# Both bias products first, then the first and third weights in turn, in a mixture of experts

### What is the reference?

```python
logits = xf @ gate_w + gate_b
scores = softmax(logits)
top_vals, top_idx = top_k(scores, 2)
cw = (one_hot(top_idx, 16) * top_vals[..., None]).sum(axis=1)
h = einsum('td,edh->teh', xf, w1) + b1
g = einsum('td,edh->teh', xf, w3) + b3
a = silu(h) * g
y = einsum('teh,ehd,te->td', a, w2, cw) + cw @ b2
```

### What was edited?

Both bias products of a tile now stand one behind the other. Then, for each half of the features, the product with the first weights is followed by that with the third weights. The inner values of the tile before are turned ahead of all of these, and no longer between z1 and z3. The waits for the two PSUM banks are taken together. Scalar, vector and GpSimd engines keep their lists.

```diff
--- before.py
+++ after.py
@@ -1563,13 +1563,19 @@
                 last = nc.tensor.transpose(x_bank[:, m * 128:(m + 1) * 128], xg[:, x.j, m * 128:(m + 1) * 128], ident)
             last.then_inc(xg_turned, 1)
 
-        def up(x, e, a, dst, done):
-            b = 0 if a == 0 else INTER
-            nc.tensor.matmul(dst, which[:, x.t:x.t + 1].to_broadcast([3 * E_, 128]), parts48[:, b:b + INTER], start=True, stop=False)
-            for m in range(DC):
-                last = nc.tensor.matmul(dst, xgT[:, x.k, m, :], weight(e, 128, a + m * INTER, INTER),
-                                        start=False, stop=m == DC - 1)
-            last.then_inc(done, 1)
+        def biases(x):
+
+            for k, dst in enumerate((z1_bank[x.b], z3_bank[x.b])):
+                nc.tensor.matmul(dst, which[:, x.t:x.t + 1].to_broadcast([3 * E_, 128]), parts48[:, k * INTER:(k + 1) * INTER],
+                                 start=True, stop=False)
+
+        def up(x, e, m):
+            z1 = nc.tensor.matmul(z1_bank[x.b], xgT[:, x.k, m, :], weight(e, 128, m * INTER, INTER), start=False, stop=m == DC - 1)
+            if m == DC - 1:
+                z1.then_inc(z1_done, 1)
+            z3 = nc.tensor.matmul(z3_bank[x.b], xgT[:, x.k, m, :], weight(e, 128, W3 + m * INTER, INTER), start=False, stop=m == DC - 1)
+            if m == DC - 1:
+                z3.then_inc(z3_done, 1)
 
         def turn_a(x):
 
@@ -1595,15 +1601,15 @@
 
         def tile(x):
             e = expert(x.t)
-            pe.wait_ge(xgT_ready, x.t + 1)
-            if x.has(2):
-                pe.wait_ge(silu_done, x.t - 1)
-            up(x, e, 0, z1_bank[x.b], z1_done)
             if x.before():
                 turn_a(x.before())
             if x.has(2):
+                pe.wait_ge(silu_done, x.t - 1)
                 pe.wait_ge(a_ready, x.t - 1)
-            up(x, e, W3, z3_bank[x.b], z3_done)
+            biases(x)
+            pe.wait_ge(xgT_ready, x.t + 1)
+            for m in range(DC):
+                up(x, e, m)
             if x.after():
                 turn(x.after())
             if x.before():
```

### Where does the old version spend its time?

One profiled execution on the slowest core, in us unless ns is written; L12 is line 12 of the kernel. 1 busy time (PEld: TensorE's weight loads), 2 busy tenths in 40 slices (PEclk: granted clock), 3 DMA queues, 4 the chain that ended last, 5 costly groups with the idle time before them and its releaser, 6 DMA issues. The chain is left out here.

```text
span 1542.0 us, 28323 instructions
## 1 busy us (share of the span) xinstructions
PE 1416.3 (92%) x10917; PEld 1006.2 (65%) x10917; DVE 734.9 (48%) x2010; ACT 574.6 (37%) x1221; POOL 431.5 (28%) x300
## 2 busy tenths in 40 slices
PE   3289889999999999999999999999889889999996
PEld 2266657766776777677667767766666656666664
DVE  3115365566566556656656565665444441222221
ACT  0033352455246245524634452463233223333332
POOL 0006042023303412340332234033100124554543
PEclk7689989999999999999999999999999999999998
DMA  8301010001001000100100010000008223333332
GB/s 288 136 1 47 1 47 1 2 9 55 1 10 55 1 2 9 55 1 10 33 23 1 9 55 1 10 9 1 2 9 326 89 86 49 54 50 56 49 56 31
DMA packets 31630, 66.63 MB, mean 43 GB/s; under 512 B 13031, under 2 KB 24439, under 8 KB 28124
## 3 DMA queue, kind: packets, MB, share of 16 engines
q1 hardware_dynamic: 18374, 51.09, 9.9%
q0 software_dynamic: 11328, 13.42, 5.5%
q10 hardware_dynamic: 1798, 0.32, 0.1%
HBM read 53.30 MB, written 12.11 MB: 42 GB/s over the span
## 5 line engine op out<-in xcount | busy, mean ns | idle before, releaser
L622 ACT ACTIVATE we<-bank 128x288 f32<-128x288 f32 (+3 forms) x352 | 165.5, 513 | 250.0 <-PE bank L862 91.0
L596 POOL TENSOR_TENSOR var<-var,const 100x36 f32<-100x36 f32 x32 | 202.1, 6314 | 60.0 <-DVE we L1243 58.6
L784 PE MATMUL bank<-xTB,we 128*128 128x288 f32 x704 | 199.8, 420 | 11.8 <-DVE big L1292 7.3
L784 PEld LDWEIGHTS bank<-xTB,we 128*128 128x128 f32 x704 | 128.4, 194 | 61.8 <-issue 20.2
L1570 PE MATMUL bank<-we,big 128*128 x408 | 148.0, 485 | 0.0
L862 PE MATMUL bank<-we 128*128 128x288 f32 x512 | 134.1, 414 | 1.7 <-ACT we L622 1.7
L784 PE MATMUL bank<-big,we 128*128 128x288 f32 x512 | 125.5, 406 | 0.0
L874 PE MATMUL bank<-we 128*101 128x512 f32 x256 | 120.7, 601 | 0.3
L784 PE MATMUL bank<-we 128*128 128x288 f32 x448 | 115.1, 413 | 4.5 <-DVE load L1096 3.9
L1272 DVE SCALAR_TENSOR_TENSOR big<-bank,const,zb 128x288 f32<-128x288 f32 x128 | 66.2, 518 | 102.0 <-PE bank L818 98.9
L1532 POOL DMA_INDIRECT out<-w_out,slot x51 | 81.0, 1587 | 119.6 <-ACT w_out L1648 109.7
(11 more groups left out here) (175 smaller groups left out, 2182.6 us busy)
## 6 DMA issues: line engine op xcount, KB each, us to landing
we<-in_we SPq DMA_DIRECT2D x1, 11968.0 KB, 33.0
we<-in_patches_t SPq DMA_DIRECT2D x8, 864.0 KB, 5.4
we<-in_patches SPq DMA_DIRECT2D x8, 864.0 KB, 8.1
we<-in_we SPq DMA_DIRECT2D x1, 3264.0 KB, 13.3
we<-in_w_qkv SPq DMA_DIRECT2D x1, 3072.0 KB
token_x<-xg SPq DMA_DIRECT2D x8, 288.0 KB, 2.9
out<-big SPq DMA_DIRECT2D x8, 288.0 KB, 2.9
we<-in_we SPq DMA_DIRECT2D x1, 2176.0 KB, 12.5
```

The lines of the kernel that those rows point to most:

```text
L596: nc.gpsimd.tensor_tensor(var[:, 2, :], var[:, 1, :], minus[0:SP2, 0:L], ALU.pow).then_inc(mix_rstd.sem, 1)
L622: nc.scalar.activation(dst, src, ACT.Identity, **kw).then_inc(sem.sem, 1)
L784: last = nc.tensor.matmul(dst, weight[0:n, k, cols], x[0:n, k, :], start=k == 0, stop=k == chunks - 1)
```

### How long did it take before?

| | before |
|---|---|
| median of 3 runs | 1542.39 us (1540.63 to 1543.84) |
| the profiled execution's own time | 1543.84 us |
| its span | 1542.0 us |
| TensorE busy over the span | 1416.3 us (92%) |
| TensorE busy, 1300 to 1380 us (experts) | 80.00 us of 80.00 |
| ScalarE, VectorE, GpSimd busy in the same stretch | 26.61, 16.71, 40.48 us |
| granted TensorE clock in the same stretch | 1.00 |
| z1 and z3 weight products (L1570) | 408 instructions, 148.0 us, 485 ns each |
| their bias products (L1568) | 102 instructions, 32.7 us, 320 ns each |
| results (L1592) | 306 instructions, 74.7 us, 380 ns each |

### What happened to the run time?

| | before | after |
|---|---|---|
| median of 12 runs each | 1541.1 us (1533.42 to 1544.42) | 1548.27 us (1546.37 to 1551.43) |
| the profiled execution's span | 1542.0 us | 1544.6 us |
| first turn of rows to start of the last down product | 1267.51 to 1528.92: 261.41 us | 1261.51 to 1531.78: 270.27 us |
| distance between two tiles | 5.11 us | 5.28 us |
| TensorE busy, 1300 to 1380 us | 80.00 us | 76.84 us |

What follows compares the result with a forecast made beforehand. The prediction took TensorE to bound the 51 experts' tiles, at 5.11 us each. A stall of 0.38 us less a saving of 0.20 us, times 51, gave +9 us: 1550 us, range 1541 to 1558.

Steps and rivals of the forecast that it cites:

- The stall: Ahead of each tile's down product, TensorE waits for ScalarE's copy and an exposed weight load: 0.35 to 0.4 us.
- an exposed weight load: Between the end of ScalarE's copy and the down product in each tile: about 0.15 us.
- The saving: In each tile's bias and weight groups on TensorE: one break fewer, 0.1 to 0.25 us, put at 0.2 us.
- VectorE was not in the way: VectorE's multiplication ends about 1.8 us after z1, in time for the turn of inner values some 2.5 us after z1.
- such a kernel at 1531 us: In the experts' tiles, copy just in time, joined group saves 0.22 us a tile: 1531 us; chance of faster 0.14.

### Why was the prediction right in its time, and what was off in it?

**The main cause.** The kernel became slower (1548.27 against 1541.1 us) because in every tile TensorE waits, ahead of the down product, for ScalarE's copy of the turned inner values, and that copy stands behind tanh in ScalarE's fixed order. With the products of z1 and z3 alternated, z1 is done, and tanh starts, later against the moment at which TensorE wants the copy. The wait costs 0.46 to 0.47 us a tile, more than the 0.30 us that the change saves on TensorE by putting the two bias products side by side. Shown: with the copy put ahead of tanh and TensorE's list left as changed, the distance between tiles fell from 5.28 to 4.82 us, the experts' stage from 270.27 to 246.50 us, and the kernel took 1525.07 us, where the kernel before took 1539.17 us. With the alternation undone and ScalarE's list left alone, the distance was 4.81 us and the kernel took 1526.36 us. The Trainium skill, Perfetto Trace Analysis (Optimization Strategy), says that the same gap repeating on the engine that should be full can mean that SBUF or PSUM ran short. Here it did not: the gap went with no buffer added, by the order of ScalarE's list alone.

**The stall was forecast, by its chain.** The prediction took from the trace of before that tanh starts 0.20 us after z1, that the copy starts 0.36 us later and takes 0.48 us, and that TensorE would want the result about 0.8 us after z1. All four are in the trace of after: 1401.17, 1401.37, 1401.73, an end at 1402.21, and 0.81 us from z1 to where the down product would have begun (1401.17 to 1401.98). It put the stall at 0.38 us, of which about 0.15 us was to be an exposed weight load, an estimate with no row beside it. The gap is 0.38 us, but what fills it is other: 0.23 us until the copy ends, 0.14 us from there to the first weight load (1402.35), and 0.01 us to the first product. On top of it the group of down products takes 1.39 us instead of the 1.30 us that it takes without the stall. Its first load starts 0.01 us ahead of its product instead of 0.11 us, which fits, though no run varied that by itself. So this term was 0.09 us too small. The Trainium skill, TensorE: Matmul & The Clock Gate (Part 1, Architectural detail), calls ScalarE a strict first-in, first-out engine and says that TensorE can pull weight loads ahead of products in flight. The trace agrees on both: the copy's input was turned at 1398.47 us, and the copy still waited behind tanh until 1401.73 us; and the down product's first load starts 0.11 us ahead of its product where nothing stalls.

**The saving was sized too low.** The prediction gave 0.1 to 0.25 us, and took 0.2 us, for one break fewer between biases and weight products. With the biases paired and the order of all else kept, the distance fell from 5.11 to 4.81 us: 0.30 us, and the kernel from 1539.17 to 1523.66 us. The step that failed is that it looked for the saving inside the bias's own 0.25 us and one restart. A lone bias between the turn of the inner values and z3 delays in three places: the turn ahead of it takes 0.42 us instead of 0.33 us, the bias itself takes 0.25 us where it adds 0.14 us in a pair, and the four product instructions behind it take 1.29 us instead of 1.19 us.

**The two misses cancel, and that is luck.** Forecast: a stall of 0.38 us less a saving of 0.20 us, +0.18 us a tile, 9 us in all. Measured: +0.47 - 0.30 = +0.17 us a tile, 8.9 us over the stage, 7.2 us by the medians. The predicted 1550 us lies 1.7 us from the 1548.27 us measured because nearly the same 0.1 us is missing from both terms. Some of the closeness is in the sum as well: 51 times 0.18 us on the 1542.39 us given for the kernel before makes 1551.6 us and not 1550 us, which is 3.3 us from the measured time. Had the stall not come, the error in the saving would have shown: the prediction put such a kernel at 1531 us, 11 us less than before. With the copy ahead of tanh, or with the alternation undone, it took 1525.07 and 1526.36 us, 14.1 and 12.8 us less than the 1539.17 us of the kernel before, and the stage was 14.9 and 15.3 us shorter.

**VectorE was not in the way**, as forecast. The prediction had its multiplication end 1.8 us after z1 and the turn of the inner values start 2.5 us after z1; in the changed kernel the multiplication ends 1.84 us after z1 (1401.17 to 1403.01), and the turn starts 2.58 us after it (1403.75), without a wait. Even with the stall gone no wait appears there in the middle of the stage. Only the ends differ: in the changed kernel TensorE, with nothing of a tile before to work on, waited 1.02 us for VectorE once, at the first such turn.

### What carries over to other kernels?

When the order of work on one engine changes, lay the fixed order of the engines that serve it beside it: a step whose input has long been ready can still stand behind one whose input the change makes late. Price a wait not by its gap alone but also by what it adds to the group behind it, 0.09 us here. A small product of another kind between large ones should be priced by the distance between starts from the group ahead of it to the group behind it, not by its own slot; and where several parts are changed at once, time each alone: here the two biases side by side were worth 15.5 us (1523.66 against 1539.17 us), and the rest of the change took that away and more.

### What did the runs show of the hardware that was not expected?

A bf16 product of 48x352 standing alone between f32 groups costs about 0.44 us: 1.96 us from the turn of the inner values to the end of z3 with it, 1.52 us without it. Yet the second of two such products side by side adds 0.14 us (0.25 us for one until the first f32 product, 0.39 us for two). Alone, it has 0.25 us itself, and the groups ahead of and behind it are longer by 0.09 and 0.10 us. A wait that had long been satisfied in front of it is not the reason: with z3's wait moved to the start of the tile, and the bias left in place, the ratio was 0.9998.

Weight loads of the kernel before around the lone bias:

```profile
1402.18 0.09 PEld L1568 LDWEIGHTS bank<-big 48*128 48x128 bf16 x1
...
1402.43 0.89 PEld L1570 LDWEIGHTS bank<-we,big 128*128 128x128 f32 x4 [0.16 <-issue]
```

The bias product starts at 1402.18 too, and z3's first product at 1402.43, so neither load starts ahead of its product. With the two biases put side by side, and so none ahead of z3, its first weight load starts 0.11 us ahead of its product (1399.50 and 1399.61). That loads can't run ahead around such a product fits these numbers, but whether it is the type, the 48 rows or something else was not tried. That the four f32 products alternate between two PSUM banks made no difference to TensorE: 2.47 us either way.
